# SyncE issues a tile's rows two tiles after its weights, and the loads of tiles 6 to 11 without the tile tables

## The chip, the cores and the metric

The kernel runs on one core of one Trainium2 chip. The metric is the device time of one execution in microseconds (us); for the kernel before it is the median of three runs. A run counts from its start to the end of the last engine.

## What is computed

The reference is one block of a vision transformer: patches are normalised and embedded, a causal attention with a power-law bias is added, and then a mixture of experts is added. The change lies in the last part, which is this:

```python
logits = -dist2 + jnp.einsum('bld,ed->ble', x, rw) + rb
topv, topi = jax.lax.top_k(logits, TOP_K)            # TOP_K = 4 of E = 16 experts
w = jax.nn.softmax(topv, axis=-1)
hidden = jax.nn.gelu(jnp.einsum('bld,efd->blef', x, w1) + b1, approximate=False)
exp_out = jnp.einsum('blef,edf->bled', hidden, w2) + b2
sel = jnp.take_along_axis(exp_out, topi[..., None], axis=2)
fused = jnp.sum(w[..., None] * sel, axis=2)
h = h + fused
```

There are 576 tokens of 256 values, so 2304 pairs of a token and an expert. All is float32.

## The kernel before

**Sorting.** Each token's row (265 values: the normalised token, its four weights, four slots and its number) is written by GpSimd four times into the HBM tensor `x_sorted`, once for each chosen expert, with an indirect DMA (`scatter`, L359, twenty of them). The semaphore `scattered` counts them. An expert has room for five tiles of 128 rows. Tile 0 to 15 is the first tile of expert 0 to 15; tiles from 16 on are the further tiles of crowded experts. Which those are stands in tables that VectorE works out on the chip (`tile_ei`, `tile_ti`, and `used_i`, the number of tiles; `tables_ready`). In this run 25 tiles are used, 0 to 24.

**A tile.** TensorE transposes the tile's rows (`tile_T`, L1449), multiplies them with `w1` (`up`, L1460), ScalarE applies the GELU (L744), TensorE multiplies with `w2` (`down`, L1473), VectorE scales (L1131, L1143) and GpSimd adds the 128 rows to the output in HBM with an accumulating indirect DMA (`add_rows`, L572). TensorE's order is: transposes of tile i+1, `down` of tile i, `up` of tile i+1. So when the rows of tile i+1 are late, `down` of tile i stands behind them too.

**The ring.** Weights and rows lie in a ring of six slots (`RING = 6`). Per tile SyncE issues three DMAs: w1 (1028 KB), w2 (1024 KB) and the rows `xg` (132.5 KB). The w1 of tile i may overwrite its slot when the GELUs of tile i-6 are done (`act_ready`), w2 when `down` of tile i-6 is done (`y_ps`), the rows when the added rows of tile i-6 have landed in the output (`retired`, counted by GpSimd). All three go into SyncE's one queue in the order in which they are written. Tiles 0 to 3 take their rows another way (an indirect gather by GpSimd, `found_in`), tiles 4 and 5 take theirs after `scattered` (L438). After these SyncE issues `b2_rows` (L440, 2048 KB written, the biases of all experts), waits for the tables, and enters a loop over rounds of six tiles (`tiles_from`), which reads a tile's expert and place from the tables (L448, L449) before its three DMAs (L452, L455, L458).

**The end.** Tiles 0 to 11 add their rows alternately to `out` and to `odd_sum`; the two are merged after tile 11 (L586). From tile 12 on GpSimd adds one tile at a time to `out` and waits for it to land before the next (L598 to L600).

Of the kernel before, what the change touches and what calls it, by code (L numbers as in the profile page):

```python
# [14 lines left out]
B, C, IMG, PATCH = 16, 3, 96, 16  # L15
# [3 lines left out]
P = 128  # L19
ROW_TILES = -(-TOK // P)  # L20
# [12 lines left out]
E, TOP_K, F = 16, 4, 1024  # L33
FCH = F // P
COPIES = TOK * TOP_K
E_TILES = ROW_TILES
OVERFLOW_TILES = (COPIES - E) // P
TILES = E + OVERFLOW_TILES
SURE_TILES = COPIES // P
RING = 6  # L40
SLACK = -TILES % RING
# [8 lines left out]
AT_W, AT_SLOT, AT_TOK, ROW_W = D, D + TOP_K, D + 2 * TOP_K, D + 2 * TOP_K + 1  # L50
# [2 lines left out]
GROUPS = [(0, 2), (2, 3), (3, 5)]  # L53
FIRST = 4
SPLIT = 2 * RING
ASK = 5
NOBODY = 1024
AT_SEL = 384
# [74 lines left out]
def build(nc, x_tok, x_dim, consts, rows, cols, W, wattn, wproj, keysT, rwT, b2, w1exp, w2exp, out):  # L133
# [9 lines left out]
    with ctx:  # L143
# [6 lines left out]
        x_sorted = nc.dram_tensor("x_sorted", (E * E_TILES * P, ROW_W), fp32, kind="Internal").ap()  # L150
# [62 lines left out]
        b2_rows = vspace[:, 0:E * D]  # L213
# [27 lines left out]
        tile_ei = sb("tile_ei", [1, TILES + SLACK], i32)  # L241
        tile_ti = sb("tile_ti", [1, TILES + SLACK], i32)
# [8 lines left out]
        def w1_runs(k):  # L251
            return wslot(k)[:, 0:W1_COLS].rearrange("p (u n) -> p u n", u=RUNS)

        def w2_runs(k):
            return wslot(k)[:, W1_COLS:].rearrange("p (u n) -> p u n", u=RUNS)

        xg = space[:, 0:RING * (ROW_W + 3)].rearrange("p (k n) -> p k n", k=RING)
# [8 lines left out]
        def bits(cols):  # L266
# [43 lines left out]
        pt_ps, pt_ready, o_ps, o_ready, ot_ps, ot_ready = (  # L310
            sem(n) for n in ("pt_ps", "pt_ready", "o_ps", "o_ready", "ot_ps", "ot_ready"))
# [4 lines left out]
        lg_read, pos_ps, pos_read, cnt_ps, b2_in = (  # L316
            sem(n) for n in ("lg_read", "pos_ps", "pos_read", "cnt_ps", "b2_in"))
        rows_ready, tables_ready, cum_ready = sem("rows_ready"), sem("tables_ready"), sem("cum_ready")
        blank_out, scattered, out_set, out_blank = (sem(n) for n in ("blank_out", "scattered", "out_set", "out_blank"))
# [6 lines left out]
        w1_in = [sem(f"w1_in{k}") for k in range(RING)]  # L326
# [68 lines left out]
        @block.sync  # L395
        def _(sp):
            hc = PCH // 2
            for u in range(2):
                sp.dma_start(W_sb[:, u * hc:(u + 1) * hc, :],
                             W[u * hc * P:(u + 1) * hc * P, :].rearrange("(c p) n -> p c n", p=P)).then_inc(W_in[u], 16)  # L400
            for t in range(ROW_TILES):
                sp.dma_start(xT[:, t, :, :], x_dim[t, :, :].rearrange("p (c n) -> p c n", c=PCH)).then_inc(xT_in[t], 16)
                sp.dma_start(x[0:rows_of(t), t, :], x_tok[t * P:t * P + rows_of(t), :]).then_inc(x_in[t], 16)
                if t == 2:
                    sp.dma_start(const[:, :], consts).then_inc(const_in, 16)
            sp.dma_start(wattn_sb[:, :, :], wattn.rearrange("(c p) n -> p c n", p=P)).then_inc(wattn_in, 16)
            sp.dma_start(keys_sb[:, :, :], keysT.rearrange("(c p) n -> p c n", p=P)).then_inc(small_in, 16)
            sp.dma_start(rw_sb[:, :, :], rwT.rearrange("(c p) n -> p c n", p=P)).then_inc(small_in, 16)
            sp.dma_start(wproj_sb[:, :, :], wproj.rearrange("(c p) n -> p c n", p=P)).then_inc(wproj_in, 16)

            sp.wait_ge(blank_set, 2)
            sp.dma_start(x_sorted.rearrange("(t p) n -> p t n", p=P),
                         blank[:, None, :].broadcast_to([P, E * E_TILES, ROW_W])).then_inc(blank_out, 16)
            sp.dma_start(out[TOK:TOK + P, :], blank[:, 0:D]).then_inc(out_blank, 16)
            sp.dma_start(x_rows[TOK:TOK + P, :], blank[:, 0:D]).then_inc(pads_out, 16)
            for t in range(ROW_TILES):
                sp.dma_start(odd_sum[t * P:(t + 1) * P, :], blank[:, 0:D]).then_inc(odd_blank, 16)
            sp.dma_start(odd_sum[ROW_TILES * P:TOK + P, :], blank[0:TOK + P - ROW_TILES * P, 0:D]).then_inc(odd_blank, 16)

            def load_weights(i):  # L420
                sp.dma_start(w1_runs(i), w1exp[i, :, :, :].rearrange("u p n -> p u n")).then_inc(w1_in[i], 16)
                sp.dma_start(w2_runs(i), w2exp[i, :, :, :].rearrange("u p n -> p u n")).then_inc(w2_in[i], 16)

            for i in range(RING - 2):
                load_weights(i)
            sp.wait_ge(v_ps, 4)
            sp.dma_start(b2_first, b2[0:RING, :].rearrange("e n -> (e n)").partition_broadcast(P)).then_inc(b2_first_in, 16)
            sp.wait_ge(s_ps, B)
            load_weights(RING - 2)
            for t in range(ROW_TILES):  # L430
                sp.wait_ge(pr_out, t + 1)
                sp.dma_start(out[t * P:t * P + rows_of(t), :], h[0:rows_of(t), t, :]).then_inc(out_set, 16)
            for i in range(1, 3):
                sp.wait_ge(found_in[i], 16)
            load_weights(RING - 1)
            sp.wait_ge(scattered, 16 * ROW_TILES * TOP_K)
            for i in range(FIRST, RING):
                sp.dma_start(xg[:, i, 0:ROW_W], x_sorted[i * E_TILES * P:(i * E_TILES + 1) * P, :]).then_inc(xg_in[i], 16)  # L438
            sp.wait_ge(o_ps, B // 2)
            sp.dma_start(b2_rows, b2.rearrange("e n -> (e n)").partition_broadcast(P)).then_inc(b2_in, 16)  # L440
            sp.wait_ge(tables_ready, 1)
            used = sp.value_load(used_i[0:1, 0:1], min_val=SURE_TILES, max_val=TILES)

            def tiles_from(r, k):

                i = r * RING + k
                with sp.If(i < used):
                    e = sp.value_load(tile_ei[0:1, bass.ds(i, 1)], min_val=0, max_val=E - 1)  # L448
                    at = sp.value_load(tile_ti[0:1, bass.ds(i, 1)], min_val=0, max_val=E * E_TILES - 1)  # L449

                    sp.wait_ge(act_ready, 2 * (i - (RING - 1)))
                    sp.dma_start(w1_runs(k), w1exp[bass.ds(e, 1), :, :, :].rearrange("o u p n -> p (o u) n")  # L452
                                 ).then_inc(w1_in[k], 16)
                    sp.wait_ge(y_ps, i - (RING - 1))
                    sp.dma_start(w2_runs(k), w2exp[bass.ds(e, 1), :, :, :].rearrange("o u p n -> p (o u) n")  # L455
                                 ).then_inc(w2_in[k], 16)
                    sp.wait_ge(retired, i - (RING - 1))
                    sp.dma_start(xg[:, k, 0:ROW_W], x_sorted[bass.ds(at * P, P), :]).then_inc(xg_in[k], 16)  # L458
                    if k + 1 < RING:
                        tiles_from(r, k + 1)  # L460

            with sp.Fori(1, (TILES + SLACK) // RING) as r:
                tiles_from(r, 0)

        @block.gpsimd
# [1074 lines left out]
```

## Time and profile before

| | us |
|---|---|
| median of the runs before | 303.93 (302.68, 303.93, 304.66) |
| the profiled execution, its own time | 300.23 |
| span of its core | 298.2 |
| TensorE busy in the span | 273.3 |
| mean granted TensorE clock | 0.955 |

The profiled execution is one more run of the same kernel, 3.7 us shorter than the median. Around its span lie 2.03 us. All times in the rows are counted from the start of the span.

### The profile page before, as it was taken

Reading aid. Unit: us, or ns where it says so; the run is one execution under the profiler, and the core shown is the slowest. Engines: PE = TensorE matmul, PEld = TensorE weight load, DVE = VectorE, ACT = ScalarE, POOL = GpSimd, SP = SyncE. Lnnn points to the kernel's source line nnn. Section 1 sums busy time; section 2 is a strip of 40 time slices with the busy share of each in tenths; the row PEclk is TensorE's granted clock in tenths of the full one; section 3 lists DMA queues with packets and bytes.
Section 4 is the critical chain, followed back from the end, with each engine's and each line's share of the span. In section 5 each row is a group of like instructions: output and inputs, shape, how many; then the busy total and the mean of one; then the engine's idle time right before and its main releaser. Section 6 shows DMA issues by size and latency. Waiting matters only on the chain.

```text
span 298.2 us, 6264 instructions
## 1 busy us (share of the span) xinstructions
PE 273.3 (92%) x2060; PEld 247.6 (83%) x2060; DVE 119.2 (40%) x379; ACT 92.4 (31%) x282; POOL 105.9 (36%) x118
## 2 busy tenths in 40 slices
PE   8998879999777999999999999999999999999920
PEld 8886768777656899999999999999999999999910
DVE  4899784668866654112222222222222222222200
ACT  3005424554411313333333333333333333333300
POOL 4278924924175577322222222210222222223230
PEclk9999999999975599999999999999999999999985
DMA  6975999999999676899999999999769999872120
GB/s 237 397 236 185 292 301 280 284 341 387 388 402 400 216 224 245 229 333 375 375 376 371 375 374 374 375 372 323 272 157 358 276 315 337 262 237 28 25 23 13
DMA packets 50868, 84.74 MB, mean 284 GB/s; under 512 B 3200, under 2 KB 22464, under 8 KB 50720
## 3 DMA queue, kind: packets, MB, share of 16 engines
q1 hardware_dynamic: 45120, 76.64, 75.0%
q0 software_dynamic: 4784, 6.71, 11.4%
q10 hardware_dynamic: 944, 1.13, 1.1%
q8 instruction: 12, 0.20, 0.3%
q14 instruction: 8, 0.07, 0.1%
HBM read 65.73 MB, written 19.33 MB: 285 GB/s over the span
## 4 chain that ended last, share of the span: by engine, by line
PE 34%; DMA 32%; issue 17%; DVE 7%; POOL 3%; POOLq 1%; ACT 1%; SPq 1%; DVEq 0%; ACTq 0%
DMA out<-space 23%; PE ps L1460 8%; PE ps L1473 7%; DMA space<-in_x_tok 3%; DMA out<-odd_sum 3%; DMA odd_sum<-space 3%; PE ps L1234 2%; PE ps L1244 2%; PE ps L1280 2%; PE ps L1305 2%; PE ps L1406 2%; PE ps L1328 2%; PE ps L1293 2%; POOL out L572 2%; DVE stats L784 1%
## 5 line engine op out<-in xcount | busy, mean ns | idle before, releaser
L1460 PEld LDWEIGHTS ps<-space,wslots 128*128 128x128 f32 x544 | 65.6, 198 | 0.9
L1460 PE MATMUL ps<-space,wslots 128*128 128x128 f32 x544 | 65.9, 281 | 0.0
L744 ACT ACTIVATE space<-ps,wslots 128x128 f32<-128x128 f32 x136 | 38.9, 369 | 85.7 <-PE ps L1460 85.7
L1473 PE MATMUL ps<-wslots,space 128*128 128x256 f32 x272 | 61.5, 379 | 0.0
L572 POOL DMA_INDIRECT out<-space x17 | 26.4, 1554 | 91.2 <-issue 68.5
L1473 PEld LDWEIGHTS ps<-wslots,space 128*128 128x128 f32 x272 | 50.4, 190 | 6.1
L1091 DVE COPY space<-ps 128x256 f32<-128x256 f32 x24 | 10.2, 425 | 72.1 <-PE ps L1449 72.1
L744 ACT ACTIVATE space<-ps,kspace 128x128 f32<-128x128 f32 x64 | 18.3, 368 | 39.7 <-PE ps L1460 39.7
L1460 PEld LDWEIGHTS ps<-space,kspace 128*128 128x128 f32 x256 | 29.8, 192 | 0.4
L1460 PE MATMUL ps<-space,kspace 128*128 128x128 f32 x256 | 29.9, 275 | 0.0
L1473 PE MATMUL ps<-kspace,space 128*128 128x256 f32 x128 | 29.0, 379 | 0.0
L1473 PEld LDWEIGHTS ps<-kspace,space 128*128 128x128 f32 x128 | 23.7, 190 | 2.9
L1143 DVE SCALAR_TENSOR_TENSOR space<-ps,wrow,b2w 128x256 f32<-128x256 f32 x21 | 10.2, 484 | 38.5 <-PE ps L1473 38.5
L359 POOL DMA_INDIRECT x_sorted<-xa,sloti x20 | 19.5, 977 | 9.8 <-issue 5.7
L572 POOL DMA_INDIRECT odd_sum<-space x4 | 6.2, 1559 | 22.8 <-DVE space L1143 17.1
L489 POOL TENSOR_SCALAR rstd<-mv 128x1 f32<-128x1 f32 (+1 forms) x18 | 5.3, 293 | 24.5 <-DVE mv L787 24.0
L522 POOL TENSOR_TENSOR space<-space,mx 128x576 f32<-128x576 f32 x8 | 9.2, 1155 | 12.9 <-DVE mx L907 12.7
L1214 PE MATMUL ps<-kspace,space 128*128 128x256 f32 x60 | 13.2, 380 | 0.0
L714 ACT COPY space<-ps 128x512 f32<-128x512 f32 x16 | 8.6, 589 | 13.6 <-PE ps L1293 13.6
L1214 PEld LDWEIGHTS ps<-kspace,space 128*128 128x128 f32 x60 | 11.3, 190 | 1.7 <-issue 0.2
L490 POOL TENSOR_TENSOR rstd<-rstd,half_neg 128x1 f32<-128x1 f32 (+1 forms) x18 | 10.8, 597 | 1.6 <-POOL rstd L489 0.2
L1280 PE MATMUL ps<-kspace,space 128*64 128x288 f32 x64 | 9.5, 418 | 1.5 <-DVE space L902 1.3
(174 smaller groups left out, 316.6 us busy)
## 6 DMA issues: line engine op xcount, KB each, us to landing
wslots<-in_w1exp SPq DMA_DIRECT2D x17, 1028.0 KB, 11.1
wslots<-in_w2exp SPq DMA_DIRECT2D x17, 1024.0 KB, 13.2
x_sorted<-blank SPq DMA_DIRECT2D x1, 10600.0 KB, 41.0
kspace<-in_w1exp SPq DMA_DIRECT2D x8, 1028.0 KB, 10.6
kspace<-in_w2exp SPq DMA_DIRECT2D x8, 1024.0 KB, 13.4
space<-x_sorted SPq DMA_DIRECT2D x21, 132.5 KB, 10.6
vspace<-in_b SPq DMA_DIRECT2D x1, 2048.0 KB, 11.9
space<-in_x_dim SPq DMA_DIRECT2D x5, 384.0 KB, 8.7
```

The source lines that it names most:

```text
L359: pool.indirect_dma_start(out=x_sorted[:, :], out_offset=bass.IndirectOffsetOnAxis(ap=sloti[0:rows_of(t), t, k:k + 1], axis=0), in_=xa[0:r ...
L490: G.tensor_tensor(rstd[i][:, t0:t1], rstd[i][:, t0:t1], half_neg[:, 0:t1 - t0], ALU.pow).then_inc(rstd_ready[i], t1 - t0)
L522: G.tensor_tensor(S[:, u, :, :], S[:, u, :, :], mx[:, u, :, None].broadcast_to([P, HEADS, SEQ]), ALU.subtract).then_inc(s_sub, 1)
L572: pool.indirect_dma_start(out=(odd_sum if odd else out)[:, :], out_offset=bass.IndirectOffsetOnAxis(ap=to, axis=0), in_=ysb[:, k, :], in_o ...
L714: o = A.copy(PT[:, 4 * u:4 * u + 4, :], ps[:, 3 + u, :].rearrange("p (a n) -> p a n", n=P))
L744: o = A.activation(hid[:, k % 2, fc, :], ps[:, 2 * (k % 2) + half, f * P:(f + 1) * P], ACT.Gelu, bias=wslot(k)[:, b1_at(fc):b1_at(fc) + 1])
L1091: V.tensor_copy(xgT[:, k % 2, :, :], ps[:, 4, 0:D].rearrange("p (c n) -> p c n", n=P)).then_inc(xgT_ready, 1)
L1143: V.scalar_tensor_tensor(out=ysb[:, k, :], in0=ps[:, 5 + k % 2, 0:D], scalar=wrow[:, k % 2:k % 2 + 1], in1=b2w[:, k % 2, :], op0=ALU.mult, ...
L1214: o = mm(ps[:, emb_bank(t), 0:D], xT[:, t, c, :], gW[:, c, :], start=(c == 0), stop=(c == PCH - 1))
L1280: o = mm(ps[j * SLOT:(j + 1) * SLOT, scores_bank(t, c), 0:HPC * SEQ], QT[:, c, b * SEQ:b * SEQ + SLOT], Kblk[:, c, b, :, :].rearrange("p a ...
L1460: o = mm(ps[:, 2 * (k % 2) + half, f * P:(f + 1) * P], wslot(k)[:, w1_at(c, fc):w1_at(c, fc) + P], xgT[:, k % 2, c, :], start=(c == 0), st ...
L1473: o = mm(ps[:, 5 + k % 2, 0:D], hid[:, k % 2, fc, :], wslot(k)[:, W1_COLS + fc * D:W1_COLS + (fc + 1) * D], start=(fc == 0), stop=(fc == F ...
```

## The change

SyncE's part is written anew from the point behind the load of tile 5's weights. The weights of tiles 6 to 11 are issued in a plain loop, with the tile's number as the expert's, ahead of the wait for the tables. The weights of tile 6 stand ahead of the wait for `scattered`, so ahead of the rows of tiles 4 and 5 and of `b2_rows`. The rows of a tile stand behind the weights of the tile two further on (`BEHIND = 2`), in the plain loop and in the loop over the rounds, which now begins with tile 12. What each DMA waits for is the same as before. No other engine's code is changed.

```diff
@@ -53,6 +53,7 @@
 GROUPS = [(0, 2), (2, 3), (3, 5)]
 FIRST = 4
 SPLIT = 2 * RING
+BEHIND = 2
 ASK = 5
 NOBODY = 1024
 AT_SEL = 384
@@ -433,33 +434,44 @@
             for i in range(1, 3):
                 sp.wait_ge(found_in[i], 16)
             load_weights(RING - 1)
-            sp.wait_ge(scattered, 16 * ROW_TILES * TOP_K)
-            for i in range(FIRST, RING):
-                sp.dma_start(xg[:, i, 0:ROW_W], x_sorted[i * E_TILES * P:(i * E_TILES + 1) * P, :]).then_inc(xg_in[i], 16)
-            sp.wait_ge(o_ps, B // 2)
-            sp.dma_start(b2_rows, b2.rearrange("e n -> (e n)").partition_broadcast(P)).then_inc(b2_in, 16)
+            for i in range(RING, 2 * RING):
+                sp.wait_ge(act_ready, 2 * (i - (RING - 1)))
+                sp.dma_start(w1_runs(i % RING), w1exp[i, :, :, :].rearrange("u p n -> p u n")).then_inc(w1_in[i % RING], 16)
+                sp.wait_ge(y_ps, i - (RING - 1))
+                sp.dma_start(w2_runs(i % RING), w2exp[i, :, :, :].rearrange("u p n -> p u n")).then_inc(w2_in[i % RING], 16)
+                if i == RING:
+                    sp.wait_ge(scattered, 16 * ROW_TILES * TOP_K)
+                    for j in range(FIRST, RING):
+                        sp.dma_start(xg[:, j, 0:ROW_W], x_sorted[j * E_TILES * P:(j * E_TILES + 1) * P, :]).then_inc(xg_in[j], 16)
+                    sp.wait_ge(o_ps, B // 2)
+                    sp.dma_start(b2_rows, b2.rearrange("e n -> (e n)").partition_broadcast(P)).then_inc(b2_in, 16)
+                j = i - BEHIND
+                if j >= RING:
+                    sp.wait_ge(retired, j - (RING - 1))
+                    sp.dma_start(xg[:, j % RING, 0:ROW_W], x_sorted[j * E_TILES * P:(j * E_TILES + 1) * P, :]).then_inc(xg_in[j % RING], 16)
             sp.wait_ge(tables_ready, 1)
             used = sp.value_load(used_i[0:1, 0:1], min_val=SURE_TILES, max_val=TILES)
 
             def tiles_from(r, k):
 
                 i = r * RING + k
-                with sp.If(i < used):
-                    e = sp.value_load(tile_ei[0:1, bass.ds(i, 1)], min_val=0, max_val=E - 1)
-                    at = sp.value_load(tile_ti[0:1, bass.ds(i, 1)], min_val=0, max_val=E * E_TILES - 1)
-
-                    sp.wait_ge(act_ready, 2 * (i - (RING - 1)))
-                    sp.dma_start(w1_runs(k), w1exp[bass.ds(e, 1), :, :, :].rearrange("o u p n -> p (o u) n")
-                                 ).then_inc(w1_in[k], 16)
-                    sp.wait_ge(y_ps, i - (RING - 1))
-                    sp.dma_start(w2_runs(k), w2exp[bass.ds(e, 1), :, :, :].rearrange("o u p n -> p (o u) n")
-                                 ).then_inc(w2_in[k], 16)
-                    sp.wait_ge(retired, i - (RING - 1))
-                    sp.dma_start(xg[:, k, 0:ROW_W], x_sorted[bass.ds(at * P, P), :]).then_inc(xg_in[k], 16)
+                with sp.If(i - BEHIND < used):
+                    with sp.If(i < used):
+                        e = sp.value_load(tile_ei[0:1, bass.ds(i, 1)], min_val=0, max_val=E - 1)
+                        sp.wait_ge(act_ready, 2 * (i - (RING - 1)))
+                        sp.dma_start(w1_runs(k), w1exp[bass.ds(e, 1), :, :, :].rearrange("o u p n -> p (o u) n")
+                                     ).then_inc(w1_in[k], 16)
+                        sp.wait_ge(y_ps, i - (RING - 1))
+                        sp.dma_start(w2_runs(k), w2exp[bass.ds(e, 1), :, :, :].rearrange("o u p n -> p (o u) n")
+                                     ).then_inc(w2_in[k], 16)
+                    j = (k - BEHIND) % RING
+                    at = sp.value_load(tile_ti[0:1, bass.ds(i - BEHIND, 1)], min_val=0, max_val=E * E_TILES - 1)
+                    sp.wait_ge(retired, i - BEHIND - (RING - 1))
+                    sp.dma_start(xg[:, j, 0:ROW_W], x_sorted[bass.ds(at * P, P), :]).then_inc(xg_in[j], 16)
                     if k + 1 < RING:
                         tiles_from(r, k + 1)
 
-            with sp.Fori(1, (TILES + SLACK) // RING) as r:
+            with sp.Fori(2, (TILES + SLACK) // RING) as r:
                 tiles_from(r, 0)
 
         @block.gpsimd
```

SyncE's queue from the weights of tile 5 (ring slot 5, in `kspace`) on, before. `wslots` and `kspace` hold the weight slots, `vspace` holds `b2_rows`, and `space` the rows `xg`; what follows is the wait for the tables and the loop:

```order
L421 DMA kspace<-in_w1exp 128x4x514 [waits found_in2,found_in1]
L422 DMA kspace<-in_w2exp 128x4x512
L438 DMA space<-x_sorted 128x265 [waits scattered]
L438 DMA space<-x_sorted 128x265
L440 DMA vspace<-in_b 128x4096 [waits o_ps]
```

The same place in the changed kernel, up to the rows of tile 6:

```order
L422 DMA kspace<-in_w1exp 128x4x514 [waits found_in2,found_in1]
L423 DMA kspace<-in_w2exp 128x4x512
L439 DMA wslots<-in_w1exp 128x4x514 [waits act_ready]
L441 DMA wslots<-in_w2exp 128x4x512 [waits y_ps]
L445 DMA space<-x_sorted 128x265 [waits scattered]
L445 DMA space<-x_sorted 128x265
L447 DMA vspace<-in_b 128x4096 [waits o_ps]
L439 DMA wslots<-in_w1exp 128x4x514 [waits act_ready]
L441 DMA wslots<-in_w2exp 128x4x512 [waits y_ps]
L439 DMA wslots<-in_w1exp 128x4x514 [waits act_ready]
L441 DMA wslots<-in_w2exp 128x4x512 [waits y_ps]
L451 DMA space<-x_sorted 128x265 [waits retired]
```

Between `b2_rows` and the rows of tile 6 there now stand the weights of tiles 7 and 8; before there stand those of tile 6 (in the loop, below). The weights of tile 6 have moved ahead of the rows of tiles 4 and 5.

One tile of the loop over the rounds on SyncE, before:

```order
L448 TENSOR_LOAD tile_ei
L448 ISA x2
L449 REGISTER_ALU
L449 TENSOR_LOAD tile_ti
L449 ISA x2
L451 ISA
L452 ISA [waits act_ready]
L452 DMA wslots<-in_w1exp 128x4x514
L455 ISA [waits y_ps]
L455 DMA wslots<-in_w2exp 128x4x512
L458 ISA [waits retired]
L458 DMA space<-x_sorted 128x265
```

The same in the changed kernel:

```order
L461 ISA
L462 ISA [waits act_ready]
L462 DMA wslots<-in_w1exp 128x4x514
L465 ISA [waits y_ps]
L465 DMA wslots<-in_w2exp 128x4x512
L459 UNCONDITIONAL_BRANCH
L468 ISA
L468 TENSOR_LOAD tile_ti
L468 ISA x2
L469 REGISTER_ALU
L470 ISA [waits retired]
L470 DMA space<-x_sorted 128x265
```

The read of the place in the table now stands between the weights and the rows, and these rows are those of the tile two back.

## Rows read from the trace of the kernel before

**Rows 1.** The page, busy time of each engine in the span

```profile
PE 273.3 (92%) x2060; PEld 247.6 (83%) x2060; DVE 119.2 (40%) x379; ACT 92.4 (31%) x282; POOL 105.9 (36%) x118
```

**Rows 2.** TensorE's timeline from 95 us: start, duration, line, count

```profile
107.33 0.44 PE L1449 MATMUL ps<-const,space 128*128 128x128 f32 x2
...
143.62 0.38 PE L1449 MATMUL ps<-const,space 128*128 128x128 f32 x2
143.83 3.62 PE L1473 MATMUL ps<-kspace,space 128*128 128x256 f32 x16
...
281.27 3.62 PE L1473 MATMUL ps<-wslots,space 128*128 128x256 f32 x16
```

**Rows 3.** SyncE's timeline of DMA issues, 119 to 134 us, and tile 24's w1

```profile
119.61 0.82 SPq L438 DMA_DIRECT2D space<-x_sorted  x2
120.47 0.44 SPq L440 DMA_DIRECT2D vspace<-in_b  x1
...
124.28 0.72 SPq L455 DMA_DIRECT2D wslots<-in_w2exp  x1
125.22 1.29 SPq L458 DMA_DIRECT2D space<-x_sorted  x1
...
130.15 2.94 SPq L455 DMA_DIRECT2D wslots<-in_w2exp  x1
133.28 0.97 SPq L458 DMA_DIRECT2D space<-x_sorted  x1
...
256.73 0.37 SPq L452 DMA_DIRECT2D wslots<-in_w1exp  x1
```

**Rows 4.** SyncE's issues at 119.61, 125.22, 130.15, 133.28: last column us to landing

```profile
space<-x_sorted SPq DMA_DIRECT2D x1, 132.5 KB, 2.3
...
space<-x_sorted SPq DMA_DIRECT2D x1, 132.5 KB, 13.9
...
wslots<-in_w2exp SPq DMA_DIRECT2D x1, 1024.0 KB, 14.9
...
space<-x_sorted SPq DMA_DIRECT2D x1, 132.5 KB, 12.1
```

**Rows 5.** GpSimd's scatters issued 104.77 and 106.06, and the last, 117.29: landing

```profile
x_sorted<-xa,sloti POOLq DMA_INDIRECT x2, 6.7
...
x_sorted<-xa,sloti POOLq DMA_INDIRECT x1, 2.3
```

**Rows 6.** Stretches: busy by engine, granted clock, DMA share, GB/s

```profile
116.00:122.00 6.00, 6.00 (x46) 5.72 (x45) 0.49 (x1) 1.14 (x4) 4.99 (x4) 1.00 0.41 85
122.00:134.00 12.00, 12.00 (x80) 11.17 (x79) 2.34 (x6) 3.43 (x12) 1.77 (x3) 1.00 1.01 319
```

**Rows 7.** TensorE's timeline about the fall of its clock, and the stretch 84:86

```profile
65.73 1.99 PE L1328 MATMUL ps<-wproj_sb,space 128*128 128x256 f32 x8
...
80.26 0.41 PE L1316 MATMUL ps<-const,O 128*128 128x128 f32 x2 [1.76 <-DVE h L916]
...
83.88 3.65 PE L1328 MATMUL ps<-wproj_sb,space 128*128 128x256 f32 x8 [0.67 <-issue]
...
84.00:86.00 2.00, 2.00 (x5) 1.63 (x6) 1.00 (x5) 0.05 (x1) 1.55 (x2) 0.50 1.05 391
```

**Rows 8.** Timelines of VectorE (tiles 12, 24) and GpSimd (tiles 12, 24)

```profile
198.28 0.48 DVE L1143 SCALAR_TENSOR_TENSOR space<-ps,wrow,b2w 128x256 f32<-128x256 f32 x1 [1.59 <-PE ps L1473]
...
285.01 0.48 DVE L1143 SCALAR_TENSOR_TENSOR space<-ps,wrow,b2w 128x256 f32<-128x256 f32 x1 [4.28 <-PE ps L1473]
...
210.63 1.63 POOL L572 DMA_INDIRECT out<-space  x1 [9.59 <-issue]
...
288.17 1.55 POOL L572 DMA_INDIRECT out<-space  x1 [3.79 <-issue]
```

**Rows 9.** The chain of waits at its end: start us, us, what

```profile
246.83 7.24 DMA out<-space
...
282.83 3.80 DMA out<-space
```

## The prediction

> **What bounds the kernel now.** I read the page's busy shares first: TensorE is busy for 273.3 of 298.2 us, no other engine for more than 120 [rows 1]. Then TensorE's own timeline, which decides the case. The transposes of tile 1 start at 107.33 and those of tile 6 at 143.62, so 7.26 us a tile [rows 2]. `down` of tile 5 starts at 143.83 and that of tile 24, the last, at 281.27; with the 0.22 us of the transposes that the last has no more ahead of it, this is 137.66 us for 19 tiles, 7.245 each [rows 2]. A `down` takes 3.6 us and an `up` as long: nothing is left over. TensorE waits for no load anywhere from tile 1 on, so a load that comes earlier has nothing to give to it. This is against what the chain of waits suggests at first sight, where the transfers of the added rows fill its last third [rows 9]: these run beside TensorE, and only the last of them is behind its end.
>
> What can still change is (a) whether any load now comes too late, and (b) the end: VectorE finishes tile 24 at 285.49, but GpSimd issues its add only at 288.17 since the one before it had still to land [rows 8].
>
> **The start of the queue, where the order is new.** Before, SyncE issues the rows of tiles 4 and 5 at 119.61, `b2_rows` at 120.47, then the weights of tile 6 and its rows at 125.22 [rows 3]. These rows land 13.9 us later, at 139.1 [rows 4]; TensorE wants them at 143.62 [rows 2], so 4.5 us are in hand. Alone in the queue the same transfer takes 2.3 us [rows 4], so nearly all of the 13.9 is the bytes ahead of it. The rows of tile 7 (issued 133.28) land at 145.4, right behind the second half of tile 7's weights (130.15 + 14.9 = 145.05) [rows 3, 4]: the queue is served in its order.
>
> The Trainium skill says the same of the mechanism ("DMA: Bandwidth & Descriptors", Queues, rings and completion order): on each DMA engine the descriptors of one issuing queue are consumed in ring order, while different queues take turns. By that, the trace agrees.
>
> In the changed kernel the rows of tile 6 stand behind `b2_rows` and two sets of weights, those of tiles 7 and 8. That is the place which the rows of tile 7 have before, and these land 145.4 - 120.47 = 24.9 us after `b2_rows` is issued. I take off 0.9: one set of rows less is ahead (132.5 KB at 319 GB/s, 0.4 us), and SyncE no longer reads the tables and waits between the issues, which left the DMA engines a little slack (share 1.01 in 122 to 134 us, where another busy stretch shows 1.05) [rows 6, 7]. So 24.0 us.
>
> When is `b2_rows` issued? 0.86 us after `scattered` is complete, as before [rows 3]. `scattered` is complete at 119.6 before, when the last scatter, issued at 117.29, lands after 2.3 us in a nearly idle queue; scatters beside a running load of weights take 6.7 us [rows 5]. Now tile 6's weights are that load: w1 is free to go when the GELUs of tile 0 are done, at about 107, and w2 when `down` of tile 0 is, at 107.3 + 0.2 + 3.6 = 111.1 [rows 2], both behind tile 5's. They fill the hole of 116 to 122 us, where the mean DMA share is 0.41 [rows 6]: against a full share of 1.01 that is 3.6 us of idle time, and the 2.05 MB take 6.4 us at 319 GB/s. So they run out at about 122, and the last scatter lands between 119.6 and 124.0; I take 122.8, nearer to the loaded end, since weights are still on their way when it is issued. `b2_rows` then goes at 123.6, and tile 6's rows land at **147.6**, 4.0 us after TensorE wants them. Bounds: with `scattered` at 119.6 it is 144.5 to 145.4, a stall of 0.9 to 1.8; with 124.0 and nothing taken off it is 149.8, a stall of 6.2. All of it is on the path, because `down` of tile 5 is queued behind these transposes, and every later step follows.
>
> The rows of tiles 4 and 5 are behind the same wait. Issued at about 122.8 they land 2.3 to 4 us later, 126 to 127; TensorE wants tile 4's at 107.33 + 3 x 7.26 = 129.1 [rows 2, 4]. Nothing lost, with 2 us in hand. From tile 7 on: rows land one set of weights apart (139.1 to 145.4, 6.3 us [rows 3, 4]) and are wanted 7.25 apart, so each tile is 1 us better off than the one before it. The stall happens once. Later still a slot comes free only as TensorE goes on: w2 of tile j+2 waits for `down` of tile j-4, which ends about 18 us before tile j's transposes, against some 12 to 14 us of landing. Enough, with 4 us over.
>
> **The clock: +1.7.** Before, TensorE waits 1.76 us at 78.5 and is sparsely used until 83.9; then the granted clock is 0.50, the lower of its two levels (1.2 GHz), and eight matmuls (L1328) take 3.65 us where the same take 1.99 at 2.4 GHz [rows 7]: 1.7 us lost before it is full again. A stall of 4 us is longer than that wait, so I expect one such stretch behind it. Bounds: 0, and twice the amount, 3.4. The Trainium skill ("TensorE: Matmul & The Clock Gate", HAM oscillation — how this bites in real kernels) tells that waits for DMAs between bursts of matmuls drop the clock; it changes no term here.
>
> **The end: -1.7.** GpSimd is 12 us behind VectorE at tile 12 (210.63 against 198.76) and 2.7 behind at tile 24 (288.17 against 285.49) [rows 8]. It catches up only when the loads are over: an add lands in 3.8 us then, against 7.24 at 246.83 [rows 9]. In the changed kernel weights no longer queue behind `retired`; the last set, tile 24's, can go when `down` of tile 18 is done, in the old times at 143.83 + 13 x 7.245 + 3.6 = 241.6, where it goes at 256.73 before [rows 2, 3]. GpSimd then needs some 5 us a tile (3.8 and the 1.5 below) where TensorE takes 7.25, gains 2 us on each from about tile 19 on and is fully caught up at tile 24. Its last add then starts 1.0 us behind VectorE (at least nothing, at most the 1.54 that lie between the landing at 286.63 and this add [rows 8, 9]; part of that is spent ahead of the wait for VectorE, so I take two thirds), at 286.5 instead of 288.17. Bounds: 0 and -2.7, all of the lag.
>
> **Costs of nothing.** Reading the place from the table between weights and rows is the same read as before at another place. The two further turns of the loop that issue rows only are over long before the last add. SyncE's own time is hidden by its waits; uncovered, it would be the 1 to 2 us between issues, once.
>
> **The sum.** 300.23 + 4.0 + 1.7 - 1.7 = 304.2 for the profiled execution. That one is 3.7 us shorter than the median of the runs; the difference of 4.0 applied to the median gives **307.9**. About 1% (3 us) is what a measurement of this kernel can tell from no change.
>
> **Rivals.**
> - Short stall, clock kept. If the scatters land early (`scattered` by 121), the stall is 0.9 to 2.5 us and TensorE's clock may hold, as it does through smaller holes before. +1.7 - 1.7 = 0: 303.9. For it: the last scatters before land in 2.3 us. Against: then nothing runs beside them.
> - No stall. The moved weights fill idle time only, and as tile 6's are done before `b2_rows` starts, the DMA engines have no more bytes to carry to tile 6's rows than my count says, but carry them faster than in the stretch of 319 GB/s: at the 391 GB/s of [rows 7] the 6.1 MB ahead of the rows take 16 us and not 19, and the rows land by 144. What is left is the end, -1.7: 302.2. This decides on the other side of no change; it turns at a stall of 1.7 without a clock loss. Against: `b2_rows` is in the same stretch before and is itself what makes it slow.
> - Worse. `scattered` at 124 or later, then tile 4's rows late too, and two stretches of low clock: +6.2 + 3.4 - 1.0 = +8.6, 312.5.
> - Faster by more. The runs that make the median took 3.7 us longer than the profiled one. If these were waits of TensorE for weights that SyncE holds back behind `retired`, they would go: -3.7 - 1.7 = -5.4, 298.5. For it: SyncE does wait there. Against: the profile shows not one such wait.
>
> **Chances.** The forecast 0.42, short stall 0.25, no stall 0.15, worse 0.10, faster by more 0.08. Of the forecast's own cases a quarter ends within 3 us. So slower by over 1%: 0.42 x 0.75 + 0.10 and a little of the short stalls with a clock loss, 0.46; faster 0.08; within 1% the rest, 0.46. The range runs from the case without a stall, 302.0, to 311.0 within the bad one, and leaves out the faster case and half of the worse one.
>
> **What would show it.** In the profile of the changed kernel: a hole of 3 to 6 us in TensorE's timeline ahead of the transposes of tile 6, and none elsewhere from tile 1 on; the rows of tile 6 landing at 147 to 148; `scattered` (the issue of tile 4's rows) at 122 to 124; the granted clock at 0.50 for a few us behind the hole; GpSimd's last add 1 us behind VectorE's last scaling. I am wrong if tile 6's rows land before TensorE wants them, or if a hole stands at another tile.

## The result, and the profile after

The changed kernel takes 305.79 us in the median of 15 runs (302.42 to 309.79), the kernel before 302.59 in 15 runs (299.48 to 304.66), a little less than the 303.93 of its first three. The ratio is 1.0099, with a 95% interval of 1.0063 to 1.0136: slower by 1.0%, some 3.0 us. (All ratios here leave out the slow executions, those more than 1.5% above the fastest of their kernel.) The forecast was +4.0 us, to 307.9. The profiled execution took 305.79 us, with a span of 303.6 (before 298.2). It is at the median of its runs, while the profiled execution of the kernel before, 300.23, is 2.4 us below the median of its own; so the two profiles differ by more than the runs do.

TensorE's timeline first, with the idle time ahead of a row in brackets; `up` is L1472 now, the transposes L1461 and `down` L1485:

```profile
108.80 3.62 PE L1485 MATMUL ps<-wslots,space 128*128 128x256 f32 x16
...
141.24 3.73 PE L1472 MATMUL ps<-space,kspace 128*128 128x128 f32 x32
147.74 0.44 PE L1461 MATMUL ps<-const,space 128*128 128x128 f32 x2 [2.77 <-DMA space<-x_sorted]
148.01 3.62 PE L1485 MATMUL ps<-kspace,space 128*128 128x256 f32 x16
...
285.45 3.62 PE L1485 MATMUL ps<-wslots,space 128*128 128x256 f32 x16
```

There is one hole, and it stands where the forecast put it, ahead of the transposes of tile 6. From the first `down` to the last it is 176.65 us; the kernel before has 173.66 (281.27 in [rows 2], from its first `down`, which is this row):

```profile
107.61 3.62 PE L1473 MATMUL ps<-wslots,space 128*128 128x256 f32 x16
```

The hole costs 2.99 us. The first `down` starts 1.2 us later than in the profile before. That is ahead of the hole, and it differs from kernel to kernel without a pattern (104.8 to 109.3 in the profiles below, 105.6 to 107.6 in the four that share nothing of the change).

SyncE's issues at the new place, to set beside [rows 3]:

```profile
123.53 0.88 SPq L445 DMA_DIRECT2D space<-x_sorted  x2
124.45 0.43 SPq L447 DMA_DIRECT2D vspace<-in_b  x1
124.93 0.43 SPq L439 DMA_DIRECT2D wslots<-in_w1exp  x1
...
128.44 0.57 SPq L441 DMA_DIRECT2D wslots<-in_w2exp  x1
129.05 7.77 SPq L451 DMA_DIRECT2D space<-x_sorted  x1
```

The landing (last column) of the rows issued at 129.05, and of the last scatter, issued at 118.52; they answer to [rows 4] and [rows 5]:

```profile
space<-x_sorted SPq DMA_DIRECT2D x1, 132.5 KB, 18.6
...
x_sorted<-xa,sloti POOLq DMA_INDIRECT x1, 5.0
```

The scatter takes 5.0 us instead of 2.3, as tile 6's weights are on their way, so the sorted rows and `b2_rows` go later. Tile 6's rows land at 129.05 + 18.6 = 147.65, which is 23.2 us after `b2_rows` was issued, and TensorE starts at 147.74. The DMA share in the old hole of 116 to 122 us is full now, 1.04 against 0.41 in [rows 6]:

```profile
116.00:122.00 6.00, 6.00 (x41) 5.59 (x40) 1.34 (x3) 1.66 (x6) 4.67 (x5) 1.00 1.04 391
...
144.00:148.00 4.00, 1.23 (x11) 1.04 (x10) 0.00 (x0) 1.51 (x6) 0.00 (x0) 1.00 1.07 368
148.00:152.00 4.00, 4.00 (x23) 3.59 (x22) 1.33 (x5) 0.00 (x0) 0.00 (x0) 1.00 1.07 386
```

The granted clock (the third column from the right) stays at 1.00 behind this hole.

Then the end. VectorE's last scaling and GpSimd's last add, to set beside [rows 8], and the first two adds after the merge with SyncE's issues about the second:

```profile
289.19 0.48 DVE L1155 SCALAR_TENSOR_TENSOR space<-ps,wrow,b2w 128x256 f32<-128x256 f32 x1 [4.21 <-PE ps L1485]
...
293.63 1.55 POOL L584 DMA_INDIRECT out<-space  x1 [3.73 <-issue]
...
215.01 1.73 POOL L584 DMA_INDIRECT out<-space  x1 [10.11 <-issue]
223.15 1.56 POOL L584 DMA_INDIRECT out<-space  x1 [6.41 <-issue]
...
222.14 0.34 SPq L470 DMA_DIRECT2D space<-x_sorted  x1
223.61 0.37 SPq L462 DMA_DIRECT2D wslots<-in_w1exp  x1
```

The last add starts 3.96 us behind VectorE's end (289.67); before it was 2.68. Forecast was 1.0. This is the step that went the other way. The sum of the profile: 1.2 (start) + 3.0 (hole) + 1.3 (lag) = 5.5 us, and the spans differ by 5.4. Without the start it is 4.3 us, where the runs show 3.0: a size that comes from one pair of profiles can be off by a us or two.

The last rows say where to look. The rows of tile 18 wait for `retired`, so for the landing of an add; so does GpSimd's next add. SyncE then goes on to the next weights. Both are set off by one landing, and the weights start 0.46 us after the add (223.61 against 223.15). In the kernel before, the same pair (the add of tile 13 and the next weights) is at 217.70 and 218.88, 1.18 us apart:

```profile
217.70 1.56 POOL L572 DMA_INDIRECT out<-space  x1 [5.43 <-issue]
...
216.72 0.34 SPq L458 DMA_DIRECT2D space<-x_sorted  x1
218.88 0.38 SPq L452 DMA_DIRECT2D wslots<-in_w1exp  x1
```

What differs on SyncE's way from those rows to the weights is one table read: before, it reads expert and place ahead of the weights, now only the expert.

### The profile page after: what moved, and what is told of

The parts are those of the page before. It is cut to its first block, busy times and chain, and to the rows that moved or that the text cites. A ratio compares the mean times of both kernels' runs of the same rounds, so it can differ in the third digit from the quotient of the medians.

```text
span 303.6 us, 6206 instructions
## 1 busy us (share of the span) xinstructions
PE 276.9 (91%) x2060; PEld 250.6 (83%) x2060; DVE 119.4 (39%) x379; ACT 92.3 (30%) x282; POOL 106.2 (35%) x118
## 4 chain that ended last, share of the span: by engine, by line
PE 74%; DMA 12%; issue 4%; DVE 4%; ACT 2%; POOL 1%; POOLq 0%; DVEq 0%; ACTq 0%
PE ps L1472 24%; PE ps L1485 23%; DMA out<-space 6%; DMA space<-x_sorted 6%; PE ps L1226 4%; PE ps L1246 2%; PE ps L1340 2%; PE ps L1256 2%; PE ps L1317 2%; PE ps L1418 2%; PE ps L1305 2%; PE ps L1292 2%; PE ps L1461 2%; PE ps L1196 1%; PE ps L1203 1%
## 5 line engine op out<-in xcount | busy, mean ns | idle before, releaser
L1472 PEld LDWEIGHTS ps<-space,wslots 128*128 128x128 f32 x544 | 65.7, 198 | 0.9
L1472 PE MATMUL ps<-space,wslots 128*128 128x128 f32 x544 | 65.9, 281 | 0.0
L1485 PE MATMUL ps<-wslots,space 128*128 128x256 f32 x272 | 61.5, 379 | 0.0
L1485 PEld LDWEIGHTS ps<-wslots,space 128*128 128x128 f32 x272 | 50.4, 190 | 6.1
L1472 PEld LDWEIGHTS ps<-space,kspace 128*128 128x128 f32 x256 | 29.8, 192 | 0.4
L1472 PE MATMUL ps<-space,kspace 128*128 128x128 f32 x256 | 29.9, 275 | 0.0
L1485 PE MATMUL ps<-kspace,space 128*128 128x256 f32 x128 | 29.0, 379 | 0.0
L1485 PEld LDWEIGHTS ps<-kspace,space 128*128 128x128 f32 x128 | 23.7, 190 | 2.9
L1317 PEld LDWEIGHTS ps<-vspace,space 128*64 128x64 f32 x256 | 9.2, 148 | 3.4 <-ACT space L726 2.7
L1461 PE MATMUL ps<-const,space 128*128 128x128 f32 x48 | 9.3, 275 | 2.8 <-DMA space<-x_sorted 2.8
```

What stands on the lines that cost most here:

```text
L1317: o = mm(ps[j * SLOT:(j + 1) * SLOT, 5, a * VW:(a + 1) * VW], PT[:, a, j * SLOT:(j + 1) * SLOT], Vblk[:, 2 * t + j, a, :], start=True, sto ...
L1461: o = tr(ps[:, 4, c * P:(c + 1) * P], xg[:, k, c * P:(c + 1) * P], ident)
L1472: o = mm(ps[:, 2 * (k % 2) + half, f * P:(f + 1) * P], wslot(k)[:, w1_at(c, fc):w1_at(c, fc) + P], xgT[:, k % 2, c, :], start=(c == 0), st ...
L1485: o = mm(ps[:, 5 + k % 2, 0:D], hid[:, k % 2, fc, :], wslot(k)[:, W1_COLS + fc * D:W1_COLS + (fc + 1) * D], start=(fc == 0), stop=(fc == F ...
```

## The experiments

The lag is the start of GpSimd's last add, counted from the end of VectorE's last scaling. The theories: **A**, the hole comes from the bytes between `b2_rows` and the rows of tile 6; against it **B**, it comes from tile 6's early weights that hold back the sorted rows. And for the end **C**, the phase: a read less lets the weights fall on top of the add, the adds land later and GpSimd's lag grows; against it **D**, the early loads or the place of the code do it, **E**, the lag is not what ends the run, and **F**, it is SyncE's own time.

**Four doses of BEHIND.** The edit to the changed kernel is one number:

```diff
-BEHIND = 2
+BEHIND = 0
```

> The changed kernel with BEHIND = 0: the loads of tiles 6 to 11 stay free of the tables and the weights of tile 6 stay ahead of the sorted rows, but each tile's rows stand right behind its own weights. Theory A (bytes ahead: the hole at tile 6 comes from the weights of tiles 7 and 8 queued between b2_rows and the rows of tile 6): no set of weights is between b2_rows and tile 6's rows, so they land near 124.4 + 9.5 + 1 = 135 us, 10 us before TensorE wants them; no hole at tile 6. Rival B (the hole comes from the early weights of tile 6, which hold back the sorted rows): a hole of some 3 us stays, since that is unchanged. GpSimd's lag at the end: as in the kernel before (2.7 us) if the place of the table reads sets it, since two reads stand ahead of a tile's weights again. Ratio by A 0.996 to 1.002, by B 1.006 or more.

Measured: 1.0118 (1.0070 to 1.0165). Its rows of tile 6 are issued at 124.60 and land 10.3 us later, 134.9; no hole (173.66 us from the first `down` to the last). B is refuted, since the early weights are still there. But the lag at the last add is 7.8 us (293.29 against 285.52), and the kernel is as slow as with the hole. The ratio is outside what was expected of A. I had also misread the code in that expectation: with BEHIND = 0 the place is still read behind the weights, so only one read stands ahead of them, not two. The lag of 2.7 that it gave on that ground was wrong with it.

> The changed kernel with BEHIND = 1. Theory A: one set of weights (tile 7's) between b2_rows and the rows of tile 6, which is 5.5 to 6.3 us of the queue less than with two. They land near 147.6 - 6 = 141.6, TensorE wants them at 144.8: no hole at tile 6, and none elsewhere. Rival B: the same hole of 3 us as with two. If GpSimd's larger lag at the end (4.0 us against 2.7) comes from the table read that moved behind the weights, it stays: +1.3 us, ratio 1.002 to 1.006 by A, 1.01 by B.

Measured: 1.0102 (1.0050 to 1.0153). No hole (173.67 us); tile 6's rows land at 140.1. The ratio is the one that was given to B, but not for B's reason, since the hole is gone: I expected 1.3 us of lag more than before, and it is 4.1. Lag 6.8 us (289.66 against 282.83):

```profile
289.66 1.55 POOL L584 DMA_INDIRECT out<-space  x1 [3.82 <-issue]
...
282.35 0.48 DVE L1155 SCALAR_TENSOR_TENSOR space<-ps,wrow,b2w 128x256 f32<-128x256 f32 x1 [4.20 <-PE ps L1485]
```

So the changed kernel without its hole is not faster than with it (1.0102 against 1.0099). From the first `down` to the last add it is 184.7 us here and 184.8 there. As long as the place is read late, GpSimd's adds end the kernel at about the same time, hole or no hole. With BEHIND = 2 the loads are over sooner, so that five adds behind the merge take over 6 us to land and not six, and what that gains is lost in the hole.

> The changed kernel with BEHIND = 3. Theory A: three sets of weights between b2_rows and the rows of tile 6. They land 6 us later than with two, near 153.5: a hole of 9 us at tile 6, long enough for the granted clock to fall to 0.50 behind it, which costs 1.7 us more. Ratio about 1.03. From tile 12 on the weights are held back less by the wait for retired, so GpSimd's lag at the end may be smaller. Rival B: hole unchanged, 3 us, ratio 1.01.

Measured: 1.0324 (1.0273 to 1.0375), as A had it. TensorE's timeline and clock:

```profile
153.48 0.69 PE L1461 MATMUL ps<-const,space 128*128 128x128 f32 x2 [8.06 <-DMA space<-x_sorted]
153.96 4.81 PE L1485 MATMUL ps<-kspace,space 128*128 128x256 f32 x16
...
148.00:152.00 4.00, 0.00 (x0) 0.69 1.08 364
152.00:156.00 4.00, 2.52 (x7) 0.50 1.05 394
```

The hole is 8.06 us, the clock is at 0.50 behind it and `down` takes 4.81 us instead of 3.62: together 10.0 us (183.71 - 173.66). The lag is 1.6 us.

From the issue of `b2_rows` to the landing of tile 6's rows it is 10.8, 17.2, 23.2 and 27.6 us with 0, 1, 2 and 3 sets of weights between them, 4.4 to 6.4 us a set.

**Tile 6's weights back behind `b2_rows`** (BEHIND = 2 stays):

```diff
+            sp.wait_ge(scattered, 16 * ROW_TILES * TOP_K)
+            for j in range(FIRST, RING):
...
+            sp.dma_start(b2_rows, b2.rearrange("e n -> (e n)").partition_broadcast(P)).then_inc(b2_in, 16)
             for i in range(RING, 2 * RING):
...
-                if i == RING:
-                    sp.wait_ge(scattered, 16 * ROW_TILES * TOP_K)
-                    for j in range(FIRST, RING):
...
```

> The changed kernel with the weights of tile 6 moved back behind the sorted rows of tiles 4 and 5 and b2_rows, all else as changed (BEHIND = 2). The scatters land early again and b2_rows is issued some 2.5 us sooner, but three sets of weights (6, 7, 8) now stand between it and tile 6's rows. Theory A: 121 + 24.9 + 6.3 - 0.9 = 151 to 152, a hole of 6 to 7 us at tile 6, ratio 1.02 to 1.025. Rival B (the hole is due to the early weights): no hole, ratio 1.00.

Measured: 1.0340 (1.0291 to 1.0388), worse than forecast and against B. `b2_rows` goes at 119.88, the rows land at about 149.4, 29.5 us later with three sets between. The idle time is 8.48 us, and with the clock behind it 11.6 us are lost from first to last `down`; the lag is 3.9 us. So the early weights of tile 6, to which the forecast had put 3.1 of the 8.5 us by which it saw these rows come later, are in sum the part of the new order that helps: they hold `b2_rows` back, but they are one set less between it and the rows.

**One line moved in the kernel before**, which shares no other part of the change:

```diff
                     e = sp.value_load(tile_ei[0:1, bass.ds(i, 1)], min_val=0, max_val=E - 1)
-                    at = sp.value_load(tile_ti[0:1, bass.ds(i, 1)], min_val=0, max_val=E * E_TILES - 1)
...
+                    at = sp.value_load(tile_ti[0:1, bass.ds(i, 1)], min_val=0, max_val=E * E_TILES - 1)
                     sp.wait_ge(retired, i - (RING - 1))
```

> The kernel before with one line moved: in the loop over the rounds SyncE reads a tile's place from the table behind the tile's weights, just ahead of its rows, instead of ahead of the weights. Theory C (phase: after the merge GpSimd's next add and SyncE's next weights are set off by the same landing, and a read less ahead of the weights lets them start 0.7 us sooner, on top of the add): adds behind the merge land in 7.5 to 7.9 us instead of 5.2 to 7.2, GpSimd's lag behind VectorE at the last tile grows from 2.7 to 7 or 8 us, ratio 1.012 to 1.018, with no hole in TensorE's timeline. Rival D (the lag comes from the early loads of tiles 6 to 11, or from code that lies elsewhere): nothing changes, ratio 1.000.

Measured: 1.0197 (1.0144 to 1.0249), 2% from the place of one read. GpSimd's adds, SyncE's issues beside the first of them, and VectorE's last scaling:

```profile
226.95 1.55 POOL L571 DMA_INDIRECT out<-space  x1 [7.39 <-issue]
235.80 1.54 POOL L571 DMA_INDIRECT out<-space  x1 [7.30 <-issue]
244.66 1.55 POOL L571 DMA_INDIRECT out<-space  x1 [7.32 <-issue]
...
296.71 1.55 POOL L571 DMA_INDIRECT out<-space  x1 [3.68 <-issue]
...
225.89 0.35 SPq L457 DMA_DIRECT2D space<-x_sorted  x1
227.33 0.38 SPq L450 DMA_DIRECT2D wslots<-in_w1exp  x1
...
284.29 0.48 DVE L1142 SCALAR_TENSOR_TENSOR space<-ps,wrow,b2w 128x256 f32<-128x256 f32 x1 [4.24 <-PE ps L1472]
```

The weights start 0.38 us behind the add; an add comes every 8.8 us, where TensorE takes 7.25 a tile, so GpSimd falls back 1.5 us with every tile until the loads end. The lag at the last is 11.9 us (296.71 against 284.77), where theory C had 7 or 8. TensorE has no hole (173.67). D is refuted as far as the early loads go: this kernel has none of them.

**Both reads ahead of the weights in the changed kernel**, with BEHIND = 0 and with 2:

```diff
                 with sp.If(i - BEHIND < used):
+                    at = sp.value_load(tile_ti[0:1, bass.ds(i - BEHIND, 1)], min_val=0, max_val=E * E_TILES - 1)
                     with sp.If(i < used):
...
-                    at = sp.value_load(tile_ti[0:1, bass.ds(i - BEHIND, 1)], min_val=0, max_val=E * E_TILES - 1)
```

> The changed kernel with BEHIND = 0 and both table reads ahead of the weights again. Theory C: no hole at tile 6 (no weights ahead of its rows but tile 6's own) and the lag at the end back at 2 to 3.5 us: what is left of the change, the loads of tiles 6 to 11 without tables, is worth nothing, ratio 0.997 to 1.003. Rival D: the lag stays near 7.8 us as with BEHIND = 0 alone, ratio 1.012.

Measured: 0.9862 (0.9805 to 0.9919), faster than the kernel before, better than C said. GpSimd and VectorE at the end:

```profile
260.42 1.54 POOL L584 DMA_INDIRECT out<-space  x1 [4.92 <-issue]
...
287.50 1.55 POOL L584 DMA_INDIRECT out<-space  x1 [4.57 <-DVE space L1155]
...
286.07 0.48 DVE L1155 SCALAR_TENSOR_TENSOR space<-ps,wrow,b2w 128x256 f32<-128x256 f32 x1 [4.28 <-PE ps L1485]
```

The last add now waits for VectorE, and its lag is 0.95 us, where BEHIND = 0 with the place read late has 7.8. The adds come every 7.0 us now (table below), closer than TensorE's tiles.

> The changed kernel with both table reads ahead of the weights again, BEHIND = 2. Theory C: the hole of 3 us at tile 6 stays, the adds behind the merge land sooner (6 to 7 us) and the lag at the end falls from 4.0 to about 1 to 2: ratio 1.003 to 1.007 where the changed kernel has 1.0099. Rival D: hole 3, lag 4, ratio 1.010.

Measured: 1.0000 (0.9964 to 1.0035), below what C expected. Lag 1.4 us (290.61 against 289.18). The hole is larger in this profile, and here the clock does fall:

```profile
145.57 0.57 PE L1461 MATMUL ps<-const,space 128*128 128x128 f32 x2 [3.70 <-DMA space<-x_sorted]
145.93 5.21 PE L1485 MATMUL ps<-kspace,space 128*128 128x256 f32 x16
...
144.00:148.00 4.00, 2.43 (x7) 0.72 1.08 360
148.00:152.00 4.00, 4.00 (x22) 0.86 1.06 393
```

It costs 5.6 us in all (179.27 from first to last `down`). With the reads ahead the hole does count: 1.0000 with it, 0.9862 without.

**The merge six tiles later**, in the kernel before:

```diff
-SPLIT = 2 * RING
+SPLIT = 3 * RING
```

> The kernel before with the merge of odd_sum into out after tile 17 instead of tile 11 (SPLIT = 3 * RING). Tests whether GpSimd's chain of adds behind the merge sets the end. Theory C: tiles 12 to 17 are added with two adds in the air and retire in time, so the lag of 12 us begins at tile 18 instead of 13.4 there, and the weights are held back less; GpSimd reaches VectorE by tile 23 or 24, lag 1 us at the last, 1.7 less than before: ratio 0.992 to 0.997. Rival E (the end is TensorE's alone and 2.7 us is what GpSimd always needs): ratio 1.000.

Measured: 0.9891 (0.9836 to 0.9946), better than C said; lag 0.97 us (284.39 against 283.42):

```profile
284.39 1.55 POOL L572 DMA_INDIRECT out<-space  x1 [5.20 <-DVE space L1143]
...
282.94 0.48 DVE L1143 SCALAR_TENSOR_TENSOR space<-ps,wrow,b2w 128x256 f32<-128x256 f32 x1 [4.14 <-PE ps L1473]
```

E is refuted: the chain of adds is what ends the kernel before.

**One read more in the kernel before**, a dose on the other side:

```diff
+                    at = sp.value_load(tile_ti[0:1, bass.ds(i, 1)], min_val=0, max_val=E * E_TILES - 1)
                     at = sp.value_load(tile_ti[0:1, bass.ds(i, 1)], min_val=0, max_val=E * E_TILES - 1)
```

> The kernel before with a third table read ahead of the weights in SyncE's loop over the rounds (the read of the tile's place, done twice). Dose on the other side: SyncE does strictly more. Theory C (phase of the weights against the add): the weights start 0.7 us later than before against the add, adds behind the merge land in 4 to 6.5 us, lag at the last tile about 1 us: ratio 0.985 to 0.995. Rival F (what the read's place changes is SyncE's own time, or code placement): no gain, ratio 1.000 or above.

Measured: 0.9919 (0.9873 to 0.9966). SyncE does more and the kernel is faster, so F is refuted for SyncE's own time. That only the code's place matters isn't excluded by one kernel; but in each of the four kernels with a read moved or added, the lag grew where the weights came sooner behind the add, and shrank where they came later. An add with SyncE's issues beside it:

```profile
217.13 1.56 POOL L573 DMA_INDIRECT out<-space  x1 [5.48 <-issue]
...
216.22 0.34 SPq L459 DMA_DIRECT2D space<-x_sorted  x1
218.86 0.37 SPq L453 DMA_DIRECT2D wslots<-in_w1exp  x1
```

**The late merge in the changed kernel, and all that helped together**:

> The changed kernel with the merge after tile 17 (SPLIT = 3 * RING), which takes the adds' lag out as it did for the kernel before (ratio 0.989). What is then left of the change is the hole at tile 6 alone. Theory A with C: hole of 3 us, lag 1 us, so 3 us or 1.0% more than the kernel before with the late merge: ratio 0.997 to 1.001. If the costs overlap, less.

Measured: 1.0046 (1.0002 to 1.0091). Lag 0.96 us; the hole is 3.75 us of idle time and 5.65 with its clock. Beside the 0.9891 of the same merge without the change, the change costs 1.6% (some 0.9 to 2.3% by the two intervals), about 4.7 us: more than I expected of the hole, since I had left out the clock.

> All that helped together: tiles 6 to 11 loaded without tables, rows right behind their own weights (BEHIND = 0), both table reads ahead of the weights, merge after tile 17. The lag is at its floor of 1 us already with the early reads or with the late merge alone, so nothing adds up: ratio 0.983 to 0.990. If the gain of the early reads (0.986) had another source than the lag, the two would add: 0.975.

Measured: 0.9915 (0.9882 to 0.9948), lag 0.97 us. The gains do not add up (0.975 is outside the interval), as is to be expected if both come from the lag. The intervals of this one, of the reads ahead with BEHIND = 0, of the late merge and of the added read overlap; which of the four is best isn't settled.

All kernels in one table. The second column is how long after an add the next weights start, from the second add behind the merge on. Period is the mean from the first add behind the merge to the first one that lands in a quiet queue. The fourth column is what TensorE loses between its first and last `down` against 173.66 us, the sixth the time from the first `down` to the last add.

| kernel | weights behind the add, us | period of the adds, us | lost by TensorE, us | lag at the last, us | first `down` to last add, us | ratio |
|---|---|---|---|---|---|---|
| before, place read behind the weights | 0.4 to 0.5 | 8.8 | 0 | 11.9 | 189.8 | 1.0197 |
| changed | 0.4 to 0.9 | 8.6 | 3.0 | 4.0 | 184.8 | 1.0099 |
| changed, BEHIND = 0 | 0.4 to 0.8 | 8.3 | 0 | 7.8 | 185.6 | 1.0118 |
| changed, BEHIND = 1 | 0.4 to 1.0 | 8.6 | 0 | 6.8 | 184.7 | 1.0102 |
| changed, BEHIND = 3 | 2.9 to 5.2 | 8.2 | 10.0 | 1.6 | 189.6 | 1.0324 |
| changed, tile 6's weights late | 0.4 to 0.9 | 8.6 | 11.6 | 3.9 | 193.3 | 1.0340 |
| changed, both reads ahead | 1.1 to 1.6 | 7.5 | 5.6 | 1.4 | 184.9 | 1.0000 |
| changed, BEHIND = 0, both reads ahead | 1.1 to 1.5 | 7.0 | 0 | 0.95 | 178.8 | 0.9862 |
| before | 1.0 to 1.2 | 7.2 | 0 | 2.7 | 180.6 | 1 |
| before, one read more | 1.5 to 1.7 | 6.8 | 0 | 0.95 | 178.8 | 0.9919 |
| before, late merge | | | 0 | 0.97 | 178.8 | 0.9891 |
| changed, late merge | | | 5.7 | 0.96 | 184.5 | 1.0046 |
| all together | | | 0 | 0.97 | 178.8 | 0.9915 |

The last two columns don't agree in every size. Four kernels reach the last add 1.7 us (0.6%) sooner than the profile before and gain 0.8 to 1.4%; the changed kernel with both reads ahead is 4.3 us longer and yet level. Each kernel has one profile, and that of the kernel before is an execution 2.4 us below its median. If its last add usually comes later than in that profile, most of this would fit better; no run here shows it.

## Why the prediction came out as it did

The time was inside the range, and on the side that was forecast, by a sum of which one term had the wrong sign. That the sum came so close is in part luck: against the profile the stall was 1.0 too large, the clock's 1.7 was not there, and the end was 3.0 too low, errors that leave 0.3 between them. Nor does the time hang on the hole, which the forecast made its reason: with BEHIND = 1 the hole is gone and the time stays.

1. **TensorE is the bound, without a hole from tile 1 on.** So for TensorE: no hole in the kernel before, and 173.66 or 173.67 us from first to last `down` in every kernel whose rows come in time. But I took from it that the adds run beside TensorE and only the last of them is behind its end. That was half of the truth. The chain of waits, which I set aside, named the second bound: the kernels with the late merge and with one read more gain 1.1% and 0.8% with TensorE's tiles unchanged.
2. **The rows of tile 6 come too late.** Right in place and mechanism (the doses of BEHIND). The stall was 4.0 in the forecast and 2.99 measured. `b2_rows` went 0.92 us after the sorted rows, the last scatter took 5.0 (I had 5.5), and the way from `b2_rows` to the landing was 23.2, not 24.0. TensorE and the scatters both ran 1.2 us later than in the profile before, which cancels; what is left is 0.5 and 0.8 us less than forecast, so 2.77 us idle. That is just under the 3 to 6 us which the forecast named as the sign. The step by which tile 6's weights run out at about 122 didn't follow from its own numbers: 6.4 us of transfer into 3.6 us of idle time leave 2.8 over. Their second half landed at 123.65 (issued 112.45, 11.2 us), just behind the last scatter.
3. **Tiles 4 and 5, and 7 on: nothing.** Right, no second hole.
4. **The clock, +1.7.** Not in the profile of the changed kernel: with 2.77 us idle the clock stayed at 1.00. With 3.70 and 3.75 us idle in two kernels of the same order it fell, and the hole cost 5.6 us in all, close to the forecast's 4.0 + 1.7. Beyond the idle time the holes cost 0.2 us in the changed kernel, 1.9 to 2.0 in three others and 3.1 in the one with the longest hole; how often the changed kernel itself pays it isn't shown, since it has one profile.
5. **The end, -1.7: the step that failed.** In the pair of profiles it was +1.3, so wrong in sign; the lag was 4.0 us and not 1.0. Two sentences failed. "In the changed kernel weights no longer queue behind `retired`": they do, because the rows of tile i-2 stand in the same queue ahead of the weights of tile i+1, and GpSimd is 12 us late after the merge. And "Reading the place from the table between weights and rows is the same read as before at another place", which I had costed at nothing: moved alone, that read costs 2.0%. The part about the loads was right in direction only: they end earlier against TensorE (tile 24's w1 at 250.95 with VectorE's end at 289.67, 38.7 us ahead, before 28.8 us), and GpSimd has longer to catch up. But the forecast had this w1 at 241.6, which with the later start and the hole is 245.8: it went 5 us later, since it still waits for adds. The lag of 4.0, against 7.8 with BEHIND = 0, comes from these earlier loads and from the hole, which holds TensorE back for 3 us of it; it is 1.4 once the reads are ahead again.
6. **The sum.** +4.0 - that is 4.0 + 1.7 - 1.7 - against +3.0 in the runs. In the profile, 3.0 + 0 + 1.3, beside a start 1.2 us later.

Of the rivals, the short stall with the clock kept is nearest to what TensorE shows, a stall a little over its 0.9 to 2.5 us and a clock of 1.00. But its condition, `scattered` by 121, did not hold (123.5, as forecast), and its end term was as wrong as the forecast's. Faster by more did not happen: none of TensorE's waits was for weights.

What stays open: why weights that start 0.7 us sooner after an add make it land some 1.5 us later (7.5 to 7.7 us for the kernel with the late read, 5.2 to 7.2 for the kernel before). That the bytes of both meet is argued from the landings: 3.6 to 3.9 us without weights on their way, 7.3 to 7.9 with weights 0.4 to 0.5 us behind, 5.2 to 7.6 with 1.0 to 1.2. In its favour, the first add behind the merge with BEHIND = 0 (209.46) has no weights behind it for 5.6 us and lands in 3.9, while the six that follow take 7.3 to 7.9. But a longer spacing alone isn't a faster add: with BEHIND = 3, two adds with weights 2.9 us behind take 5.9 and 6.0. No run took the weights' bytes away alone. The Trainium skill ("DMA: Bandwidth & Descriptors", Issuing engines are not separate DMA queues) says that DMAs issued by different engines run on the same DMA engines and interleave; these landings agree with it in kind.

## What to carry to other kernels

When one engine's queue carries both urgent small transfers and bulk ones, count the bytes that stand ahead of each small one at the moment it is issued; here every set of weights moved ahead of the rows cost them 4.4 to 6.4 us. Where two engines are set off by the same landing, the work that the one does before its bulk transfer is a spacing for the other's small one: before such a step is moved or removed, look what starts at the same moment. And an engine that follows the bound by several us at the end is a bound of its own, even if the bound engine has no hole: compare its last start with the last end of what feeds it. With two such bounds, taking one away may show nothing: going from BEHIND = 2 to 1 took the hole away and gained nothing while the adds were slow, going from 2 to 0 with the reads ahead gained 1.4%.

## What the runs showed of the hardware

- An accumulating indirect DMA of 128 rows lands in 3.6 to 3.9 us in a quiet queue and in 7.3 to 7.9 when 2 MB of loads start 0.4 to 0.5 us behind it; a spacing of 1.0 to 1.2 us gives 5.2 to 7.6, one of 1.5 to 1.7 us 3.9 to 7.2.
- A table read holds SyncE for 0.5 to 0.7 us here: weights follow the rows after 1.47 us with one read (222.14 to 223.61), 2.16 with two (216.72 to 218.88), 2.64 with three (216.22 to 218.86).
- An issue can hold SyncE itself: with 6.1 MB issued in the 5 us before, the rows of tile 6 took 7.77 us to issue at 129.05, against 0.34 in a quiet queue (at 222.14). That the bytes ahead are the reason is argued, not shown.
- TensorE's granted clock held through 2.77 us idle and fell behind 3.70, 3.75, 8.06 and 8.48 us, to a mean of 0.50 over a stretch of 4 us in the longer two. The next `down`, 3.62 us at the full clock, took 5.21, 5.25, 4.81 and 6.29 us behind these four.
